# Attention with relative positions: sums in halves, value products in quarters, positional scores further ahead

**Profiler page.** The page is one execution under the profiler, slowest core; times in us unless marked ns, Lnnn a source line. Parts: engine busy times, 40 slices in busy tenths (PEclk is TensorE's granted clock), DMA queues, the critical chain, the costliest instruction groups (busy, mean ns, idle before and its releaser), DMA issues. The chain is left out here.

```text
span 3493.3 us, 104304 instructions
## 1 busy us (share of the span) xinstructions
PE 3161.6 (91%) x34876; PEld 1962.4 (56%) x34876; DVE 1710.6 (49%) x3603; ACT 2275.2 (65%) x3255; POOL 1329.0 (38%) x1341
## 2 busy tenths in 40 slices
PE   8996999999999999999999999999999999999988
PEld 5662555555555555555555555555555555555577
DVE  7771444444444444444444444444444444444457
ACT  3432777777777777777777767777777777777633
POOL 2211444444444444444444444444444444444410
PEclk9996999999999999999999999999999999999999
DMA  5977999999999999999999999999999999999862
GB/s 164 297 247 249 378 381 378 380 377 383 379 374 382 382 378 378 381 378 382 378 381 379 376 381 382 380 378 378 380 381 377 380 381 379 380 374 384 330 193 97
DMA packets 433552, 1231.26 MB, mean 352 GB/s; under 512 B 48992, under 2 KB 133472, under 8 KB 433504
## 3 DMA queue, kind: packets, MB, share of 16 engines
q1 hardware_dynamic: 430000, 1229.12, 95.8%
q10 hardware_dynamic: 3504, 1.53, 0.2%
HBM read 617.04 MB, written 613.43 MB: 352 GB/s over the span
## 5 line engine op out<-in xcount | busy, mean ns | idle before, releaser
L818 DVE CUSTOM_DVE_ANT_0 at_pos_in<-at_ps_con,at_pos_in 128x1024 f32<-128x1024 f32 x1024 | 1253.7, 1224 | 1622.0 <-PE at_ps_con L705 1184.8
L855 POOL TENSOR_SCALAR at_pos_in<-at_pos_in,at_neg_max 128x1024 f32<-128x1024 f32 x1024 | 1147.9, 1121 | 1721.8 <-DVE at_neg_max L818 1721.8
L786 ACT ACTIVATE at_pos_out<-at_ps_pos 128x1024 f32<-128x1024 f32 x1024 | 1049.6, 1025 | 652.9 <-PE at_ps_pos L705 652.9
L705 PE MATMUL at_ps_con<-at_right,at_left 32*128 32x512 f32 x4096 | 1157.6, 641 | 262.3 <-DVE at_neg_max L818 261.1
L795 ACT ACTIVATE at_prob<-at_ps_turn 128x512 f32<-128x512 f32 x2048 | 1108.8, 596 | 277.6 <-PE at_ps_turn L729 277.6
L705 PE MATMUL at_ps_pos<-at_right,at_left 32*128 32x512 f32 x4096 | 1165.2, 645 | 28.5 <-DMA at_left<-scratch_queries 20.7
L729 PE MATMUL at_ps_turn<-keep_ident,at_pos_in 128*128 128x128 f32 x8192 | 1105.0, 278 | 0.6 <-ACT at_prob L795 0.6
L729 PEld LDWEIGHTS at_ps_turn<-keep_ident,at_pos_in 128*128 128x128 f32 x8192 | 889.8, 141 | 299.0 <-ACT at_prob L795 188.1
L741 PEld LDWEIGHTS at_ps_pv<-at_prob,at_v_aug 128*32 128x32 f32 x16384 | 416.1, 109 | 387.8 <-issue 246.7
L705 PEld LDWEIGHTS at_ps_con<-at_right,at_left 32*128 32x128 f32 x4096 | 309.5, 183 | 471.3 <-ACT at_pos_out L786 367.2
L741 PE MATMUL at_ps_pv<-at_prob,at_v_aug 128*32 128x128 f32 x16384 | 553.2, 276 | 0.8 <-issue 0.8
(11 more groups left out here) (90 smaller groups left out, 1295.8 us busy)
## 6 DMA issues: line engine op xcount, KB each, us to landing
scratch_scores<-at_pos_out SPq DMA_DIRECT2D x1024, 512.0 KB, 6.1
at_pos_in<-scratch_scores SPq DMA_DIRECT2D x1024, 512.0 KB, 6.4
scratch_queries<-fr_qk SPq DMA_DIRECT2D x128, 256.0 KB, 3.9
at_left<-scratch_queries SPq DMA_DIRECT2D x127, 256.0 KB, 6.0
fr_x<-in_L_attn_x_dram SPq DMA_DIRECT2D x16, 512.0 KB, 6.9
scratch_x<-fr_x_bo SPq DMA_DIRECT2D x16, 512.0 KB, 4.8
scratch_keys<-fr_qk SPq DMA_DIRECT2D x32, 256.0 KB, 4.9
scratch_values<-fr_values SPq DMA_DIRECT2D x8, 1024.0 KB, 5.8
```

Source lines behind the costliest of these rows:

```text
L705: ins = pe.matmul(banks[:, n, :], left[side][rows, t.i * P:(t.i + 1) * P], right[side][rows, :], start=True, stop=True)
L786: act.activation(pos_out[:, t.slot, :], ps_pos[:, :, :].rearrange("p a m -> p (a m)"), ACT.Copy)\
L818: dve.tensor_tensor_reduce(pos_in[:, t.slot, :], ps_con[:, :, :].rearrange("p a m -> p (a m)"), pos_in[:, t.slot, :], -SCALE, 3.0e38, ALU. ...
L855: pool.tensor_scalar(pos_in[:, t.slot, :], pos_in[:, t.slot, :], -1.0, neg_max[:, t.slot:t.slot + 1], ALU.mult, ALU.add).then_inc(shifted, 1)
```

**Starting point.**

| what | before |
|---|---|
| median of three runs | 3496.66 us |
| the profiled execution, its time | 3495.08 us |
| the profiled execution, its span | 3493.3 us |
| TensorE busy | 3161.6 us (91%) |
| ScalarE busy | 2275.2 us (65%) |
| VectorE busy | 1710.6 us (49%) |
| DMA, mean over the span | 352 GB/s |

**Reference program.**

```python
content = jnp.einsum('bihd,bjhd->bhij', q + u_bias, k)
pos = jnp.einsum('bihd,jhd->bhij', q + v_bias, p)
pos = _relative_shift(pos)     # pad one column in front, reshape, drop the first row
attn = jax.nn.softmax((content + pos) * scale, axis=-1)
head = jnp.einsum('bhij,bjhd->bihd', attn, v).reshape(B, S, Dm)
```

**Modification.** The sum of a tile is made in two instructions of 512 keys, each waiting for its own half of the content products; the row's extreme goes from the first to the second through neg_half. TensorE issues content half 0, the two positional products, then content half 1, and each content half waits for the sum of its own bank. Value products of four tiles are issued in quarters on four steps, and copying and normalising them come two steps later and ahead of the sum in VectorE's program. Positional products are made ten tiles ahead and read back five ahead. Queries and keys are loaded as before; con_mm and scored now count twice a tile.

```diff
@@ -24,8 +24,8 @@
 UNITS = H * B
 NT = UNITS * TILES
 BODY = 2 * TILES
-LEAD = 8
-READ_LAG = 4
+LEAD = 10
+READ_LAG = 5
 RING = 8
 PITCH = S + 1
 QUAD = 4
@@ -553,7 +553,7 @@
 
         pos_out = sb("pos_out", [P, RING, S])
         pos_in = sb("pos_in", [P, RING, S])
-        neg_max = sb("neg_max", [P, RING])
+        neg_max, neg_half = sb("neg_max", [P, RING]), sb("neg_half", [P, RING])
         prob = [sb(f"prob{k}", [P, TILES, QUAD * P]) for k in range(2)]
         left = [sb(f"left{k}", [P, S]) for k in range(2)]
         right = [sb(f"right{k}", [P, HALF]) for k in range(2)]
@@ -617,7 +617,7 @@
             with eng.Fori(1, last) as r:
                 for t in range(BODY):
                     step(r, t)
-            for t in range(BODY + 10):
+            for t in range(BODY + 12):
                 step(last, t)
 
         score_dram = a["scores"]
@@ -627,7 +627,7 @@
         def _(sp):
             def load_queries(u):
                 if u.past(BODY):
-                    at_once(sp, con_mm, u.units(TILES, -TILES))
+                    at_once(sp, con_mm, u.units(2 * TILES, -2 * TILES))
                 at_once(sp, pos_mm, u.units(TILES))
                 rows = 2 * STRIP if u.last_unit() else P
                 sp.dma_start(left[u.side][0:rows:2, :],
@@ -699,23 +699,31 @@
 
         @block.tensor
         def _(pe):
-            def strips(t, side, first, banks, signal):
-                for n in range(2):
-                    rows = slice(first + STRIP * n, first + STRIP * (n + 1))
-                    ins = pe.matmul(banks[:, n, :], left[side][rows, t.i * P:(t.i + 1) * P],
-                                    right[side][rows, :], start=True, stop=True)
-                ins.then_inc(signal, 1)
-
-            def content_room(t):
-                if t.i == 0:
+            def strip(t, side, first, banks, n):
+                rows = slice(first + STRIP * n, first + STRIP * (n + 1))
+                return pe.matmul(banks[:, n, :], left[side][rows, t.i * P:(t.i + 1) * P],
+                                 right[side][rows, :], start=True, stop=True)
+
+            def content(t, n):
+                if n == 0 and t.i == 0:
                     pe.wait_ge(q_in[t.side], t.r * 16 + 16)
                     pe.wait_ge(k_in[t.side], t.r * 16 + 16)
                 if t.past(1):
-                    pe.wait_ge(scored, t.count())
+                    pe.wait_ge(scored, t.count(2, n - 1))
+                strip(t, t.side, 0, ps_con, n).then_inc(con_mm, 1)
+
+            def positional(t, side):
+                strip(t, side, 2 * STRIP, ps_pos, 0)
+                strip(t, side, 2 * STRIP, ps_pos, 1).then_inc(pos_mm, 1)
 
             def positional_room(t):
                 if t.i == 0:
                     pe.wait_ge(p_ready, t.units(1, 1))
+                    if t.past(TILES):
+                        u = Tile(t.r, t.t - TILES)
+                        pe.wait_ge(q_in[u.side], u.r * 16 + 16 * (u.unit_in_body // 2 + 1))
+                    else:
+                        pe.wait_ge(first_in, 16)
                 if t.past(1):
                     pe.wait_ge(pos_copied, t.count())
 
@@ -730,18 +738,19 @@
                                            pos_in[:, t.slot, kt * P:(kt + 1) * P], keep["ident"][:, :])
                     ins.then_inc(turned, 1)
 
-            def times_values(t, half):
-                if half == 0:
+            def times_values(t, part):
+
+                if part == 0:
                     pe.wait_ge(v_ready, t.units(1, 1))
                     pe.wait_ge(exped, t.count(2, 2 * QUAD))
                     if t.past(QUAD):
                         pe.wait_ge(pv_copied, t.quads())
-                for kt in range(TILES // 2 * half, TILES // 2 * (half + 1)):
+                for kt in range(TILES // QUAD * part, TILES // QUAD * (part + 1)):
                     for g in range(QUAD):
                         ins = pe.matmul(ps_pv[VW * g:VW * (g + 1), :], v_aug[t.side][:, kt, :],
                                         prob[t.t // QUAD % 2][:, kt, g * P:(g + 1) * P],
                                         start=(kt == 0), stop=(kt == TILES - 1))
-                if half == 1:
+                if part == QUAD - 1:
                     ins.then_inc(pv_mm, 1)
 
             def turn_heads(t):
@@ -754,27 +763,24 @@
 
             def step(r, t):
                 if Tile(r, t).real():
-                    content_room(Tile(r, t))
+                    content(Tile(r, t), 0)
                 if Tile(r, t + LEAD).real():
                     positional_room(Tile(r, t + LEAD))
+                    positional(Tile(r, t + LEAD), 1 - Tile(r, t + LEAD).side)
                 if Tile(r, t).real():
-                    strips(Tile(r, t), Tile(r, t).side, 0, ps_con, con_mm)
-                if Tile(r, t + LEAD).real():
-                    strips(Tile(r, t + LEAD), Tile(r, t).side, 2 * STRIP, ps_pos, pos_mm)
-                if t % QUAD == 2 and Tile(r, t - 6).real():
-                    times_values(Tile(r, t - 6), 0)
-                if t % QUAD == 3 and Tile(r, t - 7).real():
-                    times_values(Tile(r, t - 7), 1)
-                if t % QUAD == 1 and Tile(r, t - 9).real():
-                    turn_heads(Tile(r, t - 9))
+                    content(Tile(r, t), 1)
+                part = (t - 6) % QUAD
+                if Tile(r, t - 6 - part).real():
+                    times_values(Tile(r, t - 6 - part), part)
+                if part == 0 and Tile(r, t - 10).real():
+                    turn_heads(Tile(r, t - 10))
                 if Tile(r, t - 2).real():
                     turn(Tile(r, t - 2))
 
             pe.wait_ge(cleared, 1)
-            pe.wait_ge(first_in, 16)
             for t in range(LEAD):
                 positional_room(Tile(0, t))
-                strips(Tile(0, t), 1, 2 * STRIP, ps_pos, pos_mm)
+                positional(Tile(0, t), 1 - Tile(0, t).side)
             rounds(pe, step)
 
         @block.scalar
@@ -810,14 +816,20 @@
         def _(dve):
             def total(t):
 
-                dve.wait_ge(con_mm, t.count(1, 1))
-                dve.wait_ge(read[t.slot], t.rounds(RING, 1))
-                if t.past(RING):
-                    dve.wait_ge(shifted, t.count(1, 1 - RING))
-                dve.nop(nofuse=True)
-                dve.tensor_tensor_reduce(pos_in[:, t.slot, :], ps_con[:, :, :].rearrange("p a m -> p (a m)"),
-                                         pos_in[:, t.slot, :], -SCALE, 3.0e38, ALU.add, ALU.min,
-                                         neg_max[:, t.slot:t.slot + 1]).then_inc(scored, 1)
+                for n in range(2):
+                    keys = slice(n * HALF, (n + 1) * HALF)
+                    dve.wait_ge(con_mm, t.count(2, n + 1))
+                    if n == 0:
+                        dve.wait_ge(read[t.slot], t.rounds(RING, 1))
+                        if t.past(RING):
+                            dve.wait_ge(shifted, t.count(1, 1 - RING))
+                    else:
+                        dve.wait_ge(scored, t.count(2, 1))
+                    dve.nop(nofuse=True)
+                    low = neg_half if n == 0 else neg_max
+                    dve.tensor_tensor_reduce(pos_in[:, t.slot, keys], ps_con[:, n, :], pos_in[:, t.slot, keys], -SCALE,
+                                             3.0e38 if n == 0 else neg_half[:, t.slot:t.slot + 1], ALU.add, ALU.min,
+                                             low[:, t.slot:t.slot + 1]).then_inc(scored, 1)
 
             def copy_products(t):
                 dve.wait_ge(pv_mm, t.quads(1))
@@ -839,19 +851,19 @@
                                   ALU.mult).then_inc(normed, 1)
 
             def step(r, t):
+                if t % QUAD == 2 and Tile(r, t - 10).real():
+                    copy_products(Tile(r, t - 10))
+                if t % QUAD == 3 and Tile(r, t - 11).real():
+                    normalise(Tile(r, t - 11))
                 if Tile(r, t).real():
                     total(Tile(r, t))
-                if t % QUAD == 0 and Tile(r, t - 8).real():
-                    copy_products(Tile(r, t - 8))
-                if t % QUAD == 1 and Tile(r, t - 9).real():
-                    normalise(Tile(r, t - 9))
 
             rounds(dve, step)
 
         @block.gpsimd
         def _(pool):
             def less_maximum(t):
-                at_once(pool, scored, t.count(1, 1))
+                at_once(pool, scored, t.count(2, 2))
                 pool.tensor_scalar(pos_in[:, t.slot, :], pos_in[:, t.slot, :], -1.0, neg_max[:, t.slot:t.slot + 1],
                                    ALU.mult, ALU.add).then_inc(shifted, 1)
 
```

**Outcome.** The edit saved 1.8% of the run time.

The kernel after takes 3432.88 us (median of four, 3432.78 to 3433.05); the kernel before took 3496.17 beside it. The ratio is 0.982, with a 95% interval of 0.9807 to 0.9833: 63 us less. The profiled execution has a span of 3431.2 us (3493.3 before).

The account below looks back on a forecast made before the run. The DMA queue was taken as the bound: 8.02 MB at 410 GB/s, 19.6 us, plus 3 for the dip, 22.6 us a unit; 0.55 us less times 128, about 70 us. Forecast 3420 us, range 3290 to 3495.

Parts of the forecast that it names:

- The forecast of 3420 us: Whole kernel: 3420 us predicted, range 3290 to 3495; chance of faster 0.76, within 0.2% 0.12, slower 0.12.
- Even steps of TensorE: Attention stage: quarters of value products load every step equally, where two steps of four took 3.10 us and two 2.68.
- The sum in halves as a gain: Attention, VectorE: summing in halves gives the first bank back about half of a sum earlier, against TensorE's 0.51 us wait.
- one of two causes of the old pace: Attention: TensorE never idles in two steps of four (3.10 us) and waits for VectorE's sum in the others (2.68).
- 2.64 to 2.75 a tile: Attention, TensorE and VectorE side after the change: us per tile, some 21.5 us a unit in place of 23.2.
- The DMA queue as the next limit at 410 GB/s: Attention transfers: with a fuller queue at 410 GB/s and the dip staying, a unit needs 22.6 us.
- the queue's sum: DMA time of a unit of eight tiles: 8.02 MB / 410, 19.6 us, and 3 for the dip: 22.6 us.
- The larger lead and lag only let transfers take longer: Attention transfers: the larger lead and lag add no traffic and only allow longer transfers; no size given.
- The way to the other side: Attention: second-half content product waits for the second sum, 0.3 us more a step than the balance gives back; about 3520 us; slower 0.12.
- the balance: Attention, TensorE: the equal loading of every step by quarters of value products; its own gain was not sized separately.

**Why the prediction was right in the time and wrong in what sets it.**

The main cause of the 63 us is that TensorE no longer stands idle until a sum is done: in 2,000 us of the attention it idled for 175 us before and for none after, and a tile takes 2.85 us in place of 2.915. More was freed than gained, since quarters of the value products take 0.08 us a tile more than halves and 0.15 go to a late second content product. The larger lead is the condition for it, since without it the transfers fall behind and the kernel takes 3494.4 us. What sets the 2.85 is not the DMA queue but a chain between TensorE and VectorE: content product, the two halves of the sum, next content product.

- **The forecast of 3420 us.** Measured 3432.88, inside the range of 3290 to 3495. A gain of 76 us was forecast, 63 came.
- **Even steps of TensorE, right in kind.** It said that quarters of the value products load every step equally. Before, steps took 3.10, 3.10 and twice about 2.7; after, they lie between 2.67 and 3.09, 2.85 on average. With the values back on two steps of four the kernel took 3469.3 us. But from 380 to 700 us, before its transfers fell behind, its steps averaged 2.864 against 2.848, an estimate of 16 us; the rest of its loss of 36 us came later, with landings of 11.8 us.
- **The sum in halves as a gain, wrong beside the even steps.** It was counted as taking away one of two causes of the old pace. With only half of the rows of scores read back, a quarter less traffic, whole sums took 3383.9 us and halves 3433.7, so the halves cost 50 us. With the full traffic halves are 45 us faster (3432.9 against 3477.6), because the transfers do not keep up with the quicker pace of whole sums.
- **"2.64 to 2.75 a tile" for TensorE and VectorE, wrong.** This is the step that failed, in two terms. The value products of four steps were put at 2 x 1.01 us; in quarters they take 4 x 0.58, which with 1.07 for the products of keys, 1.02 for the transposes and 0.03 for the heads makes TensorE's own work 2.70 a tile and not 2.64. And the time that a second content product loses to the second half of the sum was put at next to nothing. It starts up to 0.33 us after the first one, 0.17 on average where 0.02 would cost nothing, and that makes 2.70 into 2.85. From the start of the content products to the first sum are 1.36 us, to the second 0.83 more, and to its end and the next product about 0.8 more: 3.00 us, where TensorE would be ready after 2.67. TensorE issues in order, so the value products and transposes behind the late product wait too. The Trainium skill, "TensorE: Matmul & The Clock Gate", section "The mechanism", says that matmuls start and end in program order while tiles on different row groups overlap. The trace agrees: with four products started together the value products follow after 1.07 us, and with one that starts 0.33 late after 1.38.
- **The DMA queue as the next limit at 410 GB/s, wrong as stated.** With only half of the rows read back, a quarter less traffic, the kernel took 3433.7 us, the same. So the queue takes nothing from the kernel after, and the nearness of the forecast to the measured time owes much to chance: the queue's sum gave 22.6 us a unit of eight tiles, the chain gives 8 x 2.85 = 22.8. But the queue is close. With whole sums in place of halves the kernel ran at 404 GB/s for a while, then at 380 with landings of 12.4 us, and took 3477.6. So 410 was held in no run; over 2,000 us the most was 388. The Trainium skill, "DMA: Bandwidth & Descriptors", section "Where 436 GB/s comes from", gives about 358 GB/s, one core's half of a memory stack's 716, as what binds transfers between HBM and SBUF. Here, where one core ran the layer, 388 was held for 2,000 us, half reads and half writes, and the measurement decides.
- **"The larger lead and lag only let transfers take longer", true but not priced.** They carry the whole result. With eight and four tiles in place of ten and five the kernel took 3494.4 us, nearly as before; with eight and four and a quarter less traffic 3428.7. With the shorter lead, landings reached 9.5 us, and the three steps between a write and its read-back, 3 x 2.85 = 8.5 us, no longer hold them. The kernel before had the same three steps, but at 8.7 us against landings of 6.1.
- **The way to the other side, right in kind, wrong in size.** A late second content product was named as what could make the kernel slower. The delay is there, but 0.15 us a step on average and less than the balance gives. The sum given for it does not come out either: 0.3 us more in each of 1,024 steps would be about 3800 us and not 3520.

Four things stay open. A queue that had fallen behind carried 378 to 383 GB/s and the one that kept up 388; three kernels show it, and none tells the cause. Nor does the rate that a kernel asks for tell whether it falls behind: the one with values on two steps asked for less than the kernel after, 385 GB/s from 560 to 700 us, and fell behind later all the same. The kernel after has landings of 7.3 us, which three steps of 2.85 would hold, yet with the shorter lead they grew past 8.5; what sets that off was not found. And neither the larger lead nor the sum in halves nor the quarters were tried on the kernel before by themselves, so how the idle time's 175 us divide among them is not shown.

**What to carry to other kernels.**

When one bank's reader is split in two, follow the chain from product to second half to the next product, not only to the first half: an engine that issues in order passes the later of the two waits on to all that follows. When a step is made shorter, compare the latency of the transfers with the number of steps ahead times the new step; a lead that was ample before may be what the gain hangs on. Try each part of a change also with the suspected limit taken away: whole sums were 45 us slower than halves with the full traffic and 50 us faster with a quarter less. And test a suspected bandwidth limit by moving less: nearly the same rate and the same share in the profile (378 to 388 GB/s, 1.02) stood for a queue that cost time in one kernel and for one that cost nothing in another. The waits told them apart better: from 1000 to 3000 us, the queue on SyncE stopped on an unfinished write 434, 263 and 120 times in the three kernels whose transfers fell behind, and never in the kernels before and after.

**What the runs showed of the hardware.**

- The DMA queue's rate is not one number. With the same bytes in every tile, the kernel after, which kept up, moved 388 GB/s over 2,000 us with landings of 7.3 and 7.5 us. The three that fell behind moved 381 with whole sums (landings 12.4 us), 378 with the shorter lead (9.5) and 383 with the values on two steps (11.8). One of them had carried 404 GB/s for 40 us before it fell behind.
- The DMA share can't tell the two apart: from 1000 to 3000 us it is 1.02 in the kernel before, in the one after and in all three that fell behind.
- A group of 16 matmuls of value products took 0.58 us from its start to the start of what follows and one of 32 took 1.01, so four quarters take 0.30 us more than two halves.
- A sum of 1,024 elements took 1.224 us, and two of 512 took 0.692 and 0.751, 0.22 us more, with 0.14 us between them.
